# Early transfers from arrays of their own, the first key projection ahead of the first scores, and another order on every engine

**Profiler page.** The page is one execution under the profiler, slowest core; times in us unless marked ns, Lnnn a source line. Parts: engine busy times, 40 slices in busy tenths (PEclk is TensorE's granted clock), DMA queues, the critical chain, the costliest instruction groups (busy, mean ns, idle before and its releaser), DMA issues.

```text
span 255.6 us, 4804 instructions; the slowest of 8 cores (253.9 to 255.6 us)
## 1 busy us (share of the span) xinstructions
PE 240.7 (94%) x1680; PEld 208.3 (81%) x1680; DVE 179.3 (70%) x384; ACT 147.5 (58%) x391; POOL 120.7 (47%) x114
## 2 busy tenths in 40 slices
PE   0899999889899999999999999999999999999994
PEld 0577768669798889998888888889888888888893
DVE  2636668876598998649784767677676867676776
ACT  2778996683989997543374535353535445353422
POOL 2477893744300160575689553534445353635202
PEclk9999999999999999999999999999999999999999
DMA  6980530000500002105034233232323323230002
GB/s 118 306 259 1 181 153 3 0 0 3 178 10 0 3 4 62 63 6 181 3 120 126 88 99 123 65 123 65 121 77 111 91 94 112 76 117 8 0 0 82
DMA packets 7798, 20.64 MB, mean 81 GB/s; under 512 B 864, under 2 KB 1632, under 8 KB 7520
## 3 DMA queue, kind: packets, MB, share of 16 engines
q1 hardware_dynamic: 7488, 20.09, 25.4%
q10 hardware_dynamic: 288, 0.26, 0.3%
HBM read 19.83 MB, written 0.52 MB: 80 GB/s over the span
## 4 chain that ended last, share of the span: by engine, by line
PE 87%; DVE 5%; issue 2%; DMA 2%; ACT 1%; DVEq 1%; POOL 0%; SPq 0%; ACTq 0%
PE banks L67 23%; PE banks L69 22%; PE banks L68 22%; PE banks L326 4%; PE banks L763 3%; PE banks L729 3%; PE banks L744 3%; PE banks L453 2%; DMA block<-in_block 2%; DVE block L1178 1%; PE banks L469 1%; PE banks L436 1%; PE banks L632 1%; PE banks L479 1%; PE banks L886 1%
## 5 line engine op out<-in xcount | busy, mean ns | idle before, releaser
L1137 POOL TENSOR_TENSOR w_low<-w_raw,w_high 128x768 fp32r<-128x768 f32 x34 | 63.1, 1858 | 51.8 <-ACT w_high L1111 51.8
L1126 ACT ACTIVATE gu_high<-gu 128x512 fp32r<-128x512 f32 (+1 forms) x35 | 21.6, 619 | 71.9 <-PE banks L69 66.4
L1178 DVE SCALAR_TENSOR_TENSOR block<-banks,combine,block 128x256 f32<-128x256 f32 x130 | 54.0, 478 | 1.8 <-PE banks L69 1.8
L69 PE MATMUL banks<-hT_low,w_high 128*128 128x512 f32 (+1 forms) x144 | 54.9, 381 | 0.0
L68 PE MATMUL banks<-hT_high,w_low 128*128 128x512 f32 (+1 forms) x144 | 54.7, 380 | 0.0
L67 PE MATMUL banks<-hT_high,w_high 128*128 128x512 f32 (+1 forms) x144 | 54.6, 379 | 0.0
L1147 DVE TENSOR_TENSOR gu<-silu,banks 128x512 f32<-128x512 f32 x34 | 23.4, 688 | 37.1 <-ACT silu L1118 35.4
L67 PE MATMUL banks<-w_high,gu_high 128*128 128x256 f32 x136 | 38.1, 280 | 0.5 <-DVE block L1178 0.5
L68 PE MATMUL banks<-w_high,gu_low 128*128 128x256 f32 x136 | 37.8, 278 | 0.0
L69 PE MATMUL banks<-w_low,gu_high 128*128 128x256 f32 x136 | 37.8, 278 | 0.0
L69 PEld LDWEIGHTS banks<-hT_low,w_high 128*128 128x128 f32 x144 | 27.1, 188 | 4.8
(11 more groups left out here) (150 smaller groups left out, 470.3 us busy)
## 6 DMA issues: line engine op xcount, KB each, us to landing
w_raw<-in_experts SPq DMA_DIRECT2D x34, 384.0 KB, 3.2
attn_w_raw<-in_attn_w SPq DMA_DIRECT2D x2, 1024.0 KB, 5.2
attn_w_raw<-in_attn_kv SPq DMA_DIRECT2D x4, 256.0 KB, 7.8
attn_w_raw<-in_attn_kv SPq DMA_DIRECT2D x2, 512.0 KB, 9.3
block<-in_block SPq DMA_DIRECT2D x3, 256.0 KB, 6.4
constants_b<-in_pack_b SPq DMA_DIRECT2D x1, 607.0 KB, 10.5
ctx<-in_ctx SPq DMA_DIRECT2D x2, 256.0 KB, 9.8
out_x<-block SPq DMA_DIRECT2D x2, 128.0 KB, 1.8
```

The lines of the kernel that those rows point to most:

```text
L69: return pe.matmul(out, ah, bl, start=False, stop=last)
L1126: act.activation(self.gh[:, e % 2, t], self.gu[:, e % 2, t], ACT.Copy).then_inc(s["hi_done"], 1)
L1137: pool.tensor_tensor(self.wl[:, r, :], self.raw[:, e % RAW, :], self.wh[:, r, :].bitcast(F32), ALU.subtract)\
L1178: dve.scalar_tensor_tensor(xb, self.outputs(e, b), self.router.comb[:, b, e:e + 1], xb, ALU.mult, ALU.add)\
```

**Starting point.**

| what | us |
|---|---|
| median of 3 runs (lowest, highest) | 259.29 (258.22, 259.57) |
| the profiled execution | 257.76, span 255.6 |
| TensorE busy in the span | 240.7 (94%), 1680 matmuls |
| VectorE, ScalarE, GpSimd busy | 179.3 (70%), 147.5 (58%), 120.7 (47%) |
| chain that ended last | TensorE 87%, VectorE 5%, issue 2%, DMA 2% |

**Task.**

```python
def reference(x, ctx_1024, g_xattn, g_ffn, ...):      # x, ctx: (32, 128, 256) fp32
    x = x + tanh(g_xattn[0]) * L0_xattn(layernorm(x), ctx, ctx)   # 8 heads of 32, softmax(q k / sqrt(32)) v
    x = x + tanh(g_ffn[0]) * L0_ffn(layernorm(x))                 # 64 small relu nets of 16 units between two products
    x = x + tanh(g_xattn[1]) * L1_xattn(layernorm(x), ctx, ...)   # w_q, w_kv, 16 heads of 64, w_out, gate
    x = x + tanh(g_ffn[1]) * L1_ffn(layernorm(x), ...)            # router: top 8 of 32 experts, and 2 shared experts
    return x
```

**Modification.** Each early transfer reads an array of its own in which its rows lie one behind another, in place of a slice of columns of a wider array. SyncE issues them in another order: the piece with the first sequence ahead of piece `b1`, the first key quarter ahead of the third and fourth sequences, the first half of the values ahead of the third key quarter, and the first three experts in rising order. TensorE runs `proj.fill(0)` ahead of the first scores, and the lists of all engines are put into another order from the start to the first experts; the steps themselves stay as they are. The diff, cut to the loads, the starts of the lists, TensorE's list and the layouts (the rest swaps neighbouring steps in the same manner):

```diff
@@ -111,11 +111,11 @@
 
         p, first, last = PIECES[name]
         at = slice(columns((BLOCK0, BLOCK1)[p], first).start, columns((BLOCK0, BLOCK1)[p], last).stop)
-        sp.dma_start(self.blocks[p][:, at], self.a[f"block{p}"][0][:, at]).then_inc(self.piece_loaded[name], 16)
+        sp.dma_start(self.blocks[p][:, at], self.a[f"piece_{name}"][0]).then_inc(self.piece_loaded[name], 16)
 
     def load_context(self, sp, p):
         sp.dma_start(self.cv[:, 2 * p:2 * p + 2, :],
-                     self.a["ctx"][0][:, 2 * p * D:2 * (p + 1) * D].rearrange("p (b d) -> p b d", b=2))\
+                     self.a["ctx"][p].rearrange("p (b d) -> p b d", b=2))\
           .then_inc(self.cv_loaded[p], 16)
 
     def load_more_constants(self, sp):
@@ -226,14 +226,12 @@
         sp.dma_start(self.raw[:, c % 2, :], self.k.a["attn_w"][c - 2]).then_inc(self.loaded[c % 2], 16)
 
     def load_keys(self, sp, q):
-        half = self.CHUNK // 2
-        at = slice(q % 2 * half // 2, (q % 2 + 1) * half // 2)
-        sp.dma_start(self.raw[:, self.KEY, self.quarter(q)], self.k.a["attn_kv"][self.KEY, q // 2][:, at])\
+        sp.dma_start(self.raw[:, self.KEY, self.quarter(q)], self.k.a["attn_keys"][q])\
           .then_inc(self.key_loaded[q], 16)
 
     def load_half(self, sp, c, i):
         at = slice(i * self.CHUNK // 2, (i + 1) * self.CHUNK // 2)
-        sp.dma_start(self.raw[:, c, at], self.k.a["attn_kv"][c, i]).then_inc(self.half_loaded[c][i], 16)
+        sp.dma_start(self.raw[:, c, at], self.k.a["attn_values"][i]).then_inc(self.half_loaded[c][i], 16)
 
     def quarter(self, q):
         return slice(q * self.CHUNK // QUARTERS, (q + 1) * self.CHUNK // QUARTERS)
@@ -1279,25 +1277,25 @@
 
         @block.sync
         def _(sp):
+            k.load_piece(sp, 'x0')
             k.load_piece(sp, 'b1')
-            k.load_piece(sp, 'x0')
             k.load_piece(sp, 'ctxT0')
+            w.load_keys(sp, 0)
             k.load_piece(sp, 'x23')
-            w.load_keys(sp, 0)
             w.load_keys(sp, 1)
+            w.load_half(sp, 1, 0)
             w.load_keys(sp, 2)
             k.load_piece(sp, 'ctxT23')
-            w.load_half(sp, 1, 0)
+            w.load_half(sp, 1, 1)
             w.load_keys(sp, 3)
-            w.load_half(sp, 1, 1)
+            k.load_context(sp, 0)
             k.load_context(sp, 1)
-            k.load_context(sp, 0)
             k.load_more_constants(sp)
             w.load(sp, 3)
             w.load(sp, 2)
+            ex.load(sp, 0)
+            ex.load(sp, 1)
             ex.load(sp, 2)
-            ex.load(sp, 1)
-            ex.load(sp, 0)
             ex.load(sp, 3)
             for e in range(STEADY, NE):
                 ex.load(sp, e)
...
@@ -1312,45 +1310,45 @@
             norm0.inverse_deviation(pool, 1)
             norm0.inverse_deviation(pool, 2)
             norm0.inverse_deviation(pool, 3)
+            w.low(pool, 0, 0)
             a0.mask_keys_pool(pool, 2)
+            w.low(pool, 1, 0)
             a0.mask_keys_pool(pool, 3)
-            w.low(pool, 1, 0)
+            w.low(pool, 1, 1)
+            w.low(pool, 1, 2)
             w.context_low(pool, 0)
-            w.low(pool, 1, 1)
-            w.low(pool, 0, 0)
-            w.low(pool, 1, 2)
             w.low(pool, 1, 3)
+            k.gate_biases(pool)
+            norm1.inverse_deviation(pool, 0)
+            ffn.hidden_biases(pool)
             w.low(pool, 0, 1)
-            k.gate_biases(pool)
+            norm1.inverse_deviation(pool, 1)
+            w.context_low(pool, 1)
+            ffn.add_bias(pool, 0)
             w.low(pool, 0, 2)
...
@@ -1377,58 +1375,58 @@
         @block.vector
         def _(dve):
             norm0.moments(dve, 0)
-            norm0.moments(dve, 1)
             norm0.apply(dve, 0)
             a0.queries(dve, 0)
+            norm0.moments(dve, 1)
+            norm0.moments(dve, 2)
             norm0.apply(dve, 1)
-            norm0.moments(dve, 2)
             norm0.moments(dve, 3)
-            a0.queries(dve, 1)
             a0.maxima(dve, 0, 0)
             norm0.apply(dve, 2)
             norm0.apply(dve, 3)
+            a0.queries(dve, 1)
             a0.maxima(dve, 0, 1)
             a0.queries(dve, 2)
+            a0.maxima(dve, 1, 0)
             a0.queries(dve, 3)
-            a0.maxima(dve, 1, 0)
+            proj.copy(dve, False, 1)
+            a0.copy_probs(dve, False, 0, 0)
             a0.inverse_sums(dve, 0)
-            proj.copy(dve, False, 1)
             a0.maxima(dve, 1, 1)
-            a0.copy_probs(dve, False, 0, 0)
-            a0.inverse_sums(dve, 1)
             a0.maxima(dve, 2, 0)
             a0.output(dve, 0)
-            a0.maxima(dve, 2, 1)
             a0.residual(dve, 0)
...
@@ -1541,82 +1539,82 @@
         def _(act):
             w.context_high(act, 0)
             a0.mask_keys(act, 0)
+            w.high(act, 0, 0)
             a0.mask_keys(act, 1)
-            w.high(act, 0, 0)
-            w.high(act, 0, 1)
+            proj.copy(act, True, 0)
             a0.exponentials(act, 0, 0)
+            w.high(act, 1, 0)
             a0.exponentials(act, 0, 1)
-            w.high(act, 1, 0)
-            proj.copy(act, True, 0)
             a0.exponentials(act, 1, 0)
             w.high(act, 1, 1)
             a0.copy_probs(act, True, 0, 1)
+            w.context_high(act, 1)
+            w.high(act, 1, 2)
+            a0.copy_output(act, 0)
+            w.high(act, 1, 3)
+            k.tanh_gates(act)
             a0.exponentials(act, 1, 1)
-            a0.copy_output(act, 0)
-            w.high(act, 1, 2)
-            k.tanh_gates(act)
...
@@ -1673,45 +1671,45 @@
         @block.tensor
         def _(pe):
             a0.transposed(pe, 0)
-            a0.transposed(pe, 1)
+            proj.fill(pe, 0)
             a0.scores(pe, 0, 0)
             a0.scores(pe, 0, 1)
-            proj.fill(pe, 0)
+            a0.transposed(pe, 1)
+            proj.fill(pe, 1)
             a0.transposed(pe, 2)
             a0.transposed(pe, 3)
             a0.scores(pe, 1, 0)
-            proj.fill(pe, 1)
+            proj.fill(pe, 2)
             a0.transposed_probs(pe, 0, 0)
             a0.transposed_probs(pe, 0, 1)
             a0.scores(pe, 1, 1)
-            proj.fill(pe, 2)
             a0.values(pe, 0)
             a0.scores(pe, 2, 0)
-            a0.scores(pe, 2, 1)
             a0.turned_back(pe, 0)
             proj.fill(pe, 3)
             a0.transposed_probs(pe, 1, 0)
             a0.transposed_probs(pe, 1, 1)
+            a0.scores(pe, 2, 1)
+            a0.scores(pe, 3, 0)
+            a0.values(pe, 1)
             proj.fill(pe, 4)
-            a0.values(pe, 1)
-            a0.scores(pe, 3, 0)
-            a0.scores(pe, 3, 1)
             a0.turned_back(pe, 1)
             proj.fill(pe, 5)
             a0.transposed_probs(pe, 2, 0)
+            a0.scores(pe, 3, 1)
             a0.transposed_probs(pe, 2, 1)
             proj.fill(pe, 6)
+            a0.values(pe, 2)
             ffn.transposed(pe, 0)
-            a0.values(pe, 2)
+            a0.turned_back(pe, 2)
             ffn.first_product(pe, 0)
-            a0.turned_back(pe, 2)
-            proj.fill(pe, 7)
             a0.transposed_probs(pe, 3, 0)
             a0.transposed_probs(pe, 3, 1)
+            proj.fill(pe, 7)
+            a0.values(pe, 3)
             proj.fill(pe, 8)
-            a0.values(pe, 3)
+            a0.turned_back(pe, 3)
             proj.fill(pe, 9)
-            a0.turned_back(pe, 3)
             proj.fill(pe, 10)
             proj.fill(pe, 11)
             ffn.transposed(pe, 1)
...
@@ -1766,9 +1764,9 @@
             router.transposed(pe, 1)
             a1.projected(pe, 6)
             a1.projected(pe, 7)
+            ex.gate_and_up(pe, 1, 0, 2)
+            router.transposed(pe, 2)
             ex.gate_and_up(pe, 0, 0, 2)
-            router.transposed(pe, 2)
-            ex.gate_and_up(pe, 1, 0, 2)
             router.transposed(pe, 3)
             router.logits(pe, router_bank, 0)
             router.logits(pe, router_bank, 1)
@@ -1781,8 +1779,8 @@
             ex.gate_and_up(pe, 3)
             ex.gate_and_up(pe, 4)
             ex.down(pe, 1)
+            ex.gate_and_up(pe, 5)
             ex.down(pe, 2)
-            ex.gate_and_up(pe, 5)
             ex.down(pe, 3)
             for e in range(STEADY, NE):
                 if e + 2 < NE:
@@ -1825,15 +1823,18 @@
     block0 = {n: np.broadcast_to(v, (CORES,) + v.shape) for n, v in block0.items()}
     block0.update({"x0": x[:, 0], "x1": x[:, 1], "ctxT0": ctxT[:, 0], "ctxT1": ctxT[:, 1]})
     block1 = {"x2": x[:, 2], "x3": x[:, 3], "ctxT2": ctxT[:, 2], "ctxT3": ctxT[:, 3]}
-    halves_of = lambda w: quarters(w).reshape(P, 2, -1).transpose(1, 0, 2)
+    block = [np.concatenate([b[n] for n in names], axis=2) for b, names in ((block0, BLOCK0), (block1, BLOCK1))]
+    piece = lambda p, first, last: block[p][:, :, columns((BLOCK0, BLOCK1)[p], first).start:
+                                            columns((BLOCK0, BLOCK1)[p], last).stop]
```

(174 more changed lines are left out.)

**After the run.** New time over old: 1.0095, so slower.

The changed kernel takes 261.02 us (median of 6 runs, 260.74 to 262.28) beside 258.78 us for the kernel before (6 runs, 257.86 to 284.49): a ratio of 1.0095, 95% interval 1.0072 to 1.0118. The ratio leaves out the one run of 284.49 us, which fell into a slower state of the chip. The changed kernel is slower by almost 1%, outside the predicted range. The slowest core's span is 259.0 us in the profile (255.6 before). Beyond line 230, lines of the changed file stand two ahead of those before: L324 is the old L326, and so on.

What follows compares the result with a forecast made beforehand. TensorE was taken to bound the kernel almost everywhere, its matmuls unchanged, so only its waits could shrink: 259.3 - 0.5 (start) - 1.2 (25 to 66 us) - 0.2 (experts) = 257.4 us, range 254.8 to 260.2.

Steps and rivals of the forecast that it cites:

- 1.2 us of TensorE's waits back in the stretch from 25 to 66 us: Between start and experts: VectorE and GpSimd steps stand earlier or have more projections in front, returning 1.2 of 3.1 us.
- three waits it named: TensorE's waits from 25 to 66 us: 1.2 and 0.8 us for normalised rows, 1.1 us for the query input's low part.
- put this stretch at no change: 75 to 115 us: not among the three places said to have TensorE waits, so no gain or loss was allowed.
- The 0.5 us allowed for faster first loads: Start: TensorE waits until 6.53 us for the identity's piece; the same three pieces precede it, only faster reading helps, 0.5 us.
- the projection's new place moves work and removes little: Start: the first projection takes 3.78 us, a later one 1.99 us; TensorE is slow at first, whatever it is given.
- The rival that was named: First attention: projection ahead of scores delays softmax and normalised rows, TensorE waits, about 262 us; chance of slower 0.15.
- The 0.2 us allowed for the experts' stage: Experts: 4.1 us without a matmul, partly the tail; the order hardly changes, so 0.2 us was allowed.

**Why the prediction was wrong.**

- **The cause of the outcome.** The new order of GpSimd's list puts steps that nobody waits for yet beside two places where TensorE waits for VectorE, and there VectorE's steps became longer, so that they ended only behind GpSimd's. Two normalising steps of VectorE became 1.3 us longer together (0.75 and 1.35 us where 0.36 to 0.41 us is usual), one scaling of the probabilities 1.4 us (2.65 where 1.22 is usual). TensorE passed this on as 1.31 and 1.02 us. That sum, 2.33 us, is nearly all of the slowdown: the ratio of 1.0095 is 2.46 us of 258.78 us (interval 1.9 to 3.1). With GpSimd held back at the first place and its step put back at the second, and nothing else undone (both repairs, below), the changed kernel took 258.49 us beside 258.44 us before (ratio 1.0006, 0.9983 to 1.0029), and with two GpSimd steps moved so that the first meeting arose in the kernel before, that kernel became slower by 0.34% (0.14% to 0.54%).
- **How the Trainium skill bears on it.** The Trainium skill, SBUF — State Buffer, section "Who interferes with whom", says that VectorE and GpSimd share a pair of ports under an exclusive lock, that against a VectorE mode that uses both its pairs whichever issues first holds the shared one for its whole instruction, and that issue order decides which of them blocks. By that rule the later of the two should end after the earlier one, and the trace agrees: the normalising steps ended 0.14 and 0.15 us behind GpSimd's steps. It does not agree to the full length: a step that starts only when the other has ended should end 0.41 us behind it (normalising) or 1.22 us (scaling), and these ended 0.14, 0.15 and 1.09 us behind; whether part of the work overlaps or the recorded ends are rough stays open. That the ports are the cause was not tested apart from the meetings themselves. The other order shows too: at 69.88 us the scaling began first and kept its 1.22 us, and GpSimd's low part at 70.20 us took 2.04 us in place of 1.28. The same section of the Trainium skill says that `tensor_reduce` never contends on this chip, and here a maximum taken from PSUM at 81.41 us took its usual 1.21 us beside a GpSimd step of 0.73 us.
- **The step that failed.** The prediction expected 1.2 us of TensorE's waits back in the stretch from 25 to 66 us, since the steps that feed the normalised rows stood earlier or had more projections in front of them. It asked only whether these steps came earlier, not which step of another engine would now run beside them. Of the three waits it named (3.1 us) the one on the relu network's input fell from 1.2 to 0.8 us with 0.2 us on another engine beside it, the one on the query input's low part stayed at 1.1 us, and the one ahead of the projections grew from 0.8 to 2.2 us: 4.1 us where 1.9 us was expected. Without the two meetings the term was still too large: with both repairs the three waits came to 2.7 us, 0.4 us less than before, and the first transposes for the projections came at 51.11 us (51.14 before, means of eight cores). One reason can be read: the wait on the relu network's input stood behind a third meeting, in which a normalising step took 1.50 us. At its usual 0.41 us the rows would have been there at 44.46 us, ahead of the end of TensorE's work in front of them at 44.83 us, and the wait of 0.77 us would be gone; that is an estimate, and no run took this meeting away.
- **A place it did not look at.** Between 75 and 115 us TensorE had been busy for all of 40 us, and the prediction put this stretch at no change. A new wait of 1.2 us arose in it, because the first expert's low part on GpSimd was moved ahead of a normalisation and met VectorE.
- **The start.** The 0.5 us allowed for faster first loads was about right where it was made: TensorE's first matmul came at 6.03 us in place of 6.41 us (means of eight cores). But nothing of it was left at the first transposes for the projections, which came at 51.46 us in place of 51.14 us, a difference within the spread of the cores. On the slowest core the first key projection waited 0.8 us for its keys, and after TensorE's idle start it took 3.75 us where a later one took 1.89 us. The prediction's step that the projection's new place moves work and removes little held. How much of the start's gain belongs to the arrays of their own and how much to the order of the transfers was not separated.
- **The rival that was named.** It said that the late first scores (11.10 us in place of 8.66 us on the slowest core) would delay the normalised rows, for about 262 us. The time came out near that, but not for that reason: with the first scores as late as in the changed kernel (10.48 to 11.40 us over the cores) and both GpSimd places repaired, the time was that of before.
- **The experts.** The 0.2 us allowed for the experts' stage can't be told from nothing: with both repairs the time was 1.0006 of that before, with 0.6 us to either side.

**What to carry to other kernels.**

When a list of steps is put into another order, read for each VectorE step on the critical path what GpSimd runs in the same microsecond: a GpSimd step that nobody waits for yet can cost most of its own length there (1.43 us for one of 1.81 us). Look for it in the view of one line, where the longest duration stands beside the median (1496 beside 412 ns, 2645 beside 1224 ns), and then ask whether TensorE waits behind that step. Not every meeting costs: before the change and with both repairs one scaling took 1.67 to 1.69 us beside a GpSimd step, and no wait of TensorE followed. The cheap repair is a wait that holds the unneeded step back until the urgent one is done, or a later place in the list; both worked here.

**What the runs showed of the hardware.**

The delay between these two engines is in no list of waits: it shows up as a longer instruction of VectorE (2.65 us in place of 1.22 us), and only TensorE's wait for it (1.2 us) is listed. The cost is set by what is left of the other engine's step: with ScalarE's part put back early, GpSimd's step began 0.52 us further ahead of the scaling, and the scaling became 0.51 us shorter.

The experts' stage had two paces. From the second to the last of VectorE's 34 gated products it took 126.45 to 126.48 us on all eight cores of the kernel before, of the run with both repairs and of the run with the first expert's low part put back, and 127.87 to 127.88 us on three cores of the changed kernel (cores 2, 4 and 6), on three of the run with GpSimd held back, on two of the run with ScalarE's part put back early and on three of the kernel before with the meeting brought in. On such cores one expert's turn took 4.18 us in place of 4.13 us, with matmuls a little farther apart and no wait. The mean granted clock does not tell these cores apart: cores at 0.996 kept the faster pace in the run with both repairs. Each of these counts is from one profiled run. The slowest core of the changed kernel's profile is one of them, so 1.4 of the 3.4 us between the two profiled spans (259.0 and 255.6 us) belong to this pace. How much of the slowdown of the medians does can't be read from the profiles; the mean span over all cores and runs grew from 255.32 to 258.08 us, and was 255.47 us with both repairs. What sets the pace stays open.
